# A two-layer transformer kernel with top-2 experts: two of the four halves of the tokens dispatched by token instead of by expert slot

### What does this kernel compute?

```python
x = hidden_states.reshape(-1, h)
logits = x @ Wr.T + br
topk_vals, topk_idx = jax.lax.top_k(logits, 2)
topk_w = jax.nn.softmax(topk_vals, axis=-1)
out = jnp.zeros_like(x)
for e in range(8):
    cw = jnp.sum(topk_w * (topk_idx == e), axis=-1)
    y = gelu(x @ W1[e].T + b1[e]) @ W2[e].T + b2[e]      # 128 -> 512 -> 128
    out = out + cw[:, None] * y
z = out + x
z = (z - mean(z)) * rsqrt(var(z) + LN_EPS) * ln_w + ln_b
...
x = x + gb * z
```

### What was edited?

The second half of layer 0 and the first half of layer 1 are dispatched by token (`BY_TOKEN`). For these, the slot of each pair is computed directly, 16 indirect DMAs write token rows to their slots (two for each of eight tiles of tokens), the chunks of one, three or four blocks are loaded and stored by plain DMAs, and 16 indirect DMAs fetch each token's two results, which are weighted in `combine`. The other two halves keep gather and scatter.

The diff holds more than this. `PLAN` is written anew: each entry now has one place behind a unit's up projection, and `down`, `keep_y`, `turn_x`, `shared_cols` and the rest are written out in it, so that a down projection may come later than two units behind. Subtracting the mean and multiplying by rstd moves from VectorE to ScalarE (`x_hat`, `normalise`, `x2_hat`, `z_hat`, for which GpSimd computes `shift` too), and so does the copy of the high half of h. The stats and modulation of groups 2 and 3 of layer 0 get buffers of their own and are issued in the prologue.

```diff
+BY_TOKEN = ((0, 1), (1, 0))
...
+            def fill_slots():
+                sp.wait_ge(sem("consts"), 1)
+                sp.dma_start(xslot.rearrange("(b p) d -> p b d", p=P), ident[:, :].unsqueeze(1).broadcast_to([P, NB, D])
+                             ).then_inc(sem("slots_filled"), 16)
+
+            def x_load(l, h, i):
+                ck, n = chunk_no(l, h, i), in_chunk(i)
+                sp.wait_ge(sem(f"spread{l}{h}"), 32 * HT)
+                sp.wait_ge(sem("xsT"), ck - 1)
+                src = xslot[i * P:(i + n) * P, :].rearrange("(b p) d -> p b d", p=P)
+                sp.dma_start(xrow[:, ck % 2 * CH:ck % 2 * CH + n, 0:D], src).then_inc(xs_in(ck), 16)
+
+            def y_store(l, h, i):
+                ck, n = chunk_no(l, h, i), in_chunk(i)
+                sp.wait_ge(sem("y_kept"), ck + 1)
+                dst = yslot[(l, h)][(i + 1 - n) * P:(i + 1) * P, :].rearrange("(b p) d -> p b d", p=P)
+                sp.dma_start(dst, ysb[:, ck % 2 * CH:ck % 2 * CH + n, :]).then_inc(y_out(ck), 16)
...
+            def spread(l, h, t):
+                if t == 0:
+                    pool.wait_ge(sem("x_at"), nth_half(l, h))
+                    pool.wait_ge(sem("h2_split"), nth(l, 2 * h + 1))
+                    if (l, h) == BY_TOKEN[0]:
+                        pool.wait_ge(sem("slots_filled"), 16)
+                    else:
+                        for ck in last_chunks(*BY_TOKEN[0]):
+                            pool.wait_ge(xs_in(ck), landed(ck))
+                for k in range(2):
+                    at = x_at[:, h, k * HT + t:k * HT + t + 1]
+                    O.indirect_dma_start(out=xslot, out_offset=bass.IndirectOffsetOnAxis(ap=at, axis=0), in_=hrow[:, h, t, 0:D],
+                                         in_offset=None).then_inc(sem(f"spread{l}{h}"), 16)
+
+            def y_pick(l, g, t):
+                p, h = g % 2, g // 2
+                if t == 0:
+                    if p == 0:
+                        for ck in last_chunks(l, h):
+                            pool.wait_ge(y_out(ck), landed(ck))
+                    pool.wait_ge(sem("x_ffn"), (2 if l else 0) + p + 1)
+                for k in range(2):
+                    at = x_at[:, h, k * HT + p * TT + t:k * HT + p * TT + t + 1]
+                    O.indirect_dma_start(out=yg[:, p, k, t, :], out_offset=None, in_=yslot[(l, h)],
+                                         in_offset=bass.IndirectOffsetOnAxis(ap=at, axis=0)).then_inc(yg_in(l, g), 16)
...
+                if (l, h) in BY_TOKEN:
+                    link(V.tensor_scalar(block_f[:, :], first_b[:, :], float(P), None, ALU.mult))
+                    V.tensor_tensor(x_at[:, h, 0:n], block_f[:, :], rank_f[:, :], ALU.add).then_inc(sem("x_at"), 1)
+                    return
...
+                if by_token(ck):
+                    V.tensor_copy(ysb[:, ck % 2 * CH:ck % 2 * CH + n, :].rearrange("p b d -> p (b d)"), pY[:, 0:n * P]
+                                  ).then_inc(sem("y_kept"), 1)
+                    return
...
+                if (l, h) in BY_TOKEN:
+                    weight = [[hrow[:, h, p * TT + t, D + k:D + k + 1] for t in range(TT)] for k in range(2)]
+                    for t in range(TT):
+                        last = V.tensor_scalar(y0[:, t, :], y0[:, t, :], weight[0][t], None, ALU.mult)
+                    link(last)
+                    for t in range(TT):
+                        last = V.scalar_tensor_tensor(out=y0[:, t:t + 1, :], in0=y1[:, t:t + 1, :], scalar=weight[1][t],
+                                                      in1=y0[:, t:t + 1, :], op0=ALU.mult, op1=ALU.add)
+                    link(last)
+                else:
+                    link(V.tensor_tensor(y0, y0, y1, ALU.add))
...
+            def normed(o, src, p):
+                for t in range(TT):
+                    last = S.activation(o[:, t, :], src[:, t, :], ACT.Identity, bias=shift[p][:, t:t + 1], scale=rstd[p][:, t:t + 1])
+                return last
...
-            def modulate(l, g, o, scale, shift, done):
-                p = g % 2
-                for t in range(TT):
-                    last = V.scalar_tensor_tensor(out=o[:, t:t + 1, :], in0=X[:, g * TT + t:g * TT + t + 1, :],
-                                                  scalar=mv[p][:, t, 0:1], in1=row(l, g, scale, t),
-                                                  op0=ALU.subtract, op1=ALU.mult)
-                link(last)
-                for t in range(TT):
-                    last = V.scalar_tensor_tensor(out=o[:, t:t + 1, :], in0=o[:, t:t + 1, :], scalar=rstd[p][:, t:t + 1],
-                                                  in1=row(l, g, shift, t), op0=ALU.mult, op1=ALU.add)
-                last.then_inc(sem(done), 1)
+            def modulate(l, g, h, scale, shift, done):
+                h = by_batch(h)
+                link(V.tensor_tensor(h, h, rowg(l, g, scale), ALU.mult))
+                V.tensor_tensor(h, h, rowg(l, g, shift), ALU.add).then_inc(sem(done), 1)
...
                         pool.wait_ge(sem(name + "_mv"), nth(l, g))
+                        O.tensor_tensor(shift[p][:, :], mv[p][:, :, 0], minus1[:, :], ALU.mult).then_inc(sem("pool_chain"), 1)
+                        chain[0] += 1
                         link(O.tensor_tensor(veps[p][:, :], mv[p][:, :, 1], eps[:, which, :], ALU.add))
-                        O.tensor_tensor(rstd[p][:, :], veps[p][:, :], neghalf[:, :], ALU.pow).then_inc(sem(name + "_rstd"), 1)
+                        link(O.tensor_tensor(rstd[p][:, :], veps[p][:, :], neghalf[:, :], ALU.pow))
+                        O.tensor_tensor(shift[p][:, :], shift[p][:, :], rstd[p][:, :], ALU.mult).then_inc(sem(name + "_rstd"), 1)
```

More of the change, by code:

```diff
@@ L361, in build @@
         rstd = [sb(f"rstd{p}", [P, TT]) for p in range(2)]
+        shift = [sb(f"shift{p}", [P, TT]) for p in range(2)]
+        minus1 = sb("minus1", [P, TT])
         hn = [sb(f"hn{p}", [P, TT, D]) for p in range(2)]
@@ L408, in build @@
         rows_dram = nc.dram_tensor("rows_dram", [B, (NR0 + NR1) * D], F32, kind="Internal").ap()
+        xslot = nc.dram_tensor("xslot", [SLOTS, D], F32, kind="Internal").ap()
+        yslot = {lh: nc.dram_tensor(f"yslot{lh[0]}{lh[1]}", [SLOTS, D], F32, kind="Internal").ap() for lh in BY_TOKEN}
         xtok = [[nc.dram_tensor(f"xtok{l}{h}", [HT * P, D + 2], F32, kind="Internal").ap() for h in range(2)] for l in range(2)]
@@ L437, in build @@
         h16 = [flat(bufc[p], 3 * T, [T], F16) for p in range(2)]
+        own = 11 * TT
+        st6 += [flat(w1_free, D + n * own, [TT, 6]) for n in range(2)]
+        mv += [flat(w1_free, D + n * own + 6 * TT, [TT, 2]) for n in range(2)]
+        veps += [flat(w1_free, D + n * own + 8 * TT, [TT]) for n in range(2)]
+        rstd += [flat(w1_free, D + n * own + 9 * TT, [TT]) for n in range(2)]
+        shift += [flat(w1_free, D + n * own + 10 * TT, [TT]) for n in range(2)]
+        h_tok += [yg[:, p, 0, :, :] for p in range(2)]
+        hn += [yg[:, p, 1, :, :] for p in range(2)]
         qT = [flat(bufq[p], 0, [T]) for p in range(2)]
@@ L495, in b1, with home @@
             return 4 + w * FC + c
+        def home(l, g):
+            return g if l == 0 else g % 2
         def nth(l, g):
@@ L536, in ends_chunk, with by_token, landed, xs_in @@
             return PLACE[i] == in_chunk(i) - 1
-        def y_done(ck):
-            return 16 * sum(SIZES[c % NCH] for c in range(ck % 2, ck + 1, 2))
+        def by_token(ck):
+            return divmod(ck // NCH, 2) in BY_TOKEN
+        def landed(ck):
+            return 16 * sum(1 if by_token(c) else SIZES[c % NCH] for c in range(ck % 2, ck + 1, 2) if by_token(c) == by_token(ck))
+        def xs_in(ck):
+            return sem(f"xs_loaded{ck % 2}" if by_token(ck) else f"xs_in{ck % 2}")
+        def y_out(ck):
+            return sem(f"y_stored{ck % 2}" if by_token(ck) else f"y_out{ck % 2}")
+        def yg_in(l, g):
+            return sem(f"yg_picked{g % 2}" if (l, g // 2) in BY_TOKEN else f"yg_in{g % 2}")
+        def last_chunks(l, h):
+            return chunk_no(l, h, NB - 1) - 1, chunk_no(l, h, NB - 1)
+        def nth_weighed(ck):
+            return sum(not by_token(c) for c in range(ck + 1))
+        def nth_inverted(l, h):
+            return sum(divmod(n, 2) not in BY_TOKEN for n in range(nth_half(l, h)))
+        def yg_done(l, h):
+            kind = (l, h) in BY_TOKEN
+            return (32 * TT if kind else 32) * sum((divmod(n, 2) in BY_TOKEN) == kind for n in range(nth_half(l, h)))
         def mod_bank(k):
@@ L560, in do, with unit_call @@
                     steps[name](*args)
+            def unit_call(name, u):
+                kind = "_" + units[u][0] if name == "down" else ""
+                do(name + kind, u, *units[u][1:])
             plan = {}
-            for u, place, calls in PLAN:
-                plan[(u, place)] = [(name, *map(int, args)) for name, *args in (c.split() for c in calls.split(", "))]
-            def at(u, place):
```

(202 more changed lines are left out.)

44 lines of the change are left out of this document (19 added, 25 removed), and 426 rows, old and new, of the table PLAN.

### What did one profiled run look like?

One profiled execution on the slowest core, in us unless ns is written; L12 is line 12 of the kernel. 1 busy time (PEld: TensorE's weight loads), 2 busy tenths in 40 slices (PEclk: granted clock), 3 DMA queues, 4 the chain that ended last, 5 costly groups with the idle time before them and its releaser, 6 DMA issues.

```text
span 491.1 us, 9851 instructions
## 1 busy us (share of the span) xinstructions
PE 355.9 (72%) x2994; PEld 287.3 (59%) x2994; DVE 254.5 (52%) x965; ACT 203.5 (41%) x565; POOL 224.9 (46%) x259
## 2 busy tenths in 40 slices
PE   6384404887686549769999888988877739888970
PEld 3163303786676548639995344978776417676740
DVE  4999978568290229523587884329670104121123
ACT  2143213734352204546954355664343213444530
POOL 8202028637355577733154566052554744544350
PEclk9688555899798758989999998998898958989995
DMA  8744373421361151120002411010311142112004
GB/s 247 278 180 128 104 223 87 143 65 39 57 193 41 37 139 30 39 28 23 8 22 77 108 23 44 7 40 2 56 55 34 54 121 66 36 33 36 24 33 133
DMA packets 28112, 37.97 MB, mean 77 GB/s; under 512 B 4520, under 2 KB 17288, under 8 KB 28064
## 3 DMA queue, kind: packets, MB, share of 16 engines
q1 hardware_dynamic: 22176, 25.18, 16.3%
q0 software_dynamic: 5888, 12.16, 11.2%
HBM read 28.08 MB, written 9.25 MB: 76 GB/s over the span
## 4 chain that ended last, share of the span: by engine, by line
PE 47%; DVE 13%; issue 11%; another core or an unknown queue 10%; POOL 7%; DMA 5%; ACT 5%; ACTq 1%; SPq 0%; POOLq 0%; DVEq 0%
PE pY L697 17%; PE pH L697 15%; PE pA L697 12%; POOL ytok L1620 3%; ACT g L1109 3%; POOL xrow L1612 2%; DMA xtok<-hrow 2%; PE pT L911 2%; DMA xrow<-xtok,x_at 2%; PE pA L701 1%; POOL rstd L1573 1%; DVE st L1146 1%; DVE ysb L1498 1%; DMA yg<-ytok 1%
## 5 line engine op out<-in xcount | busy, mean ns | idle before, releaser
L1109 ACT ACTIVATE g<-pH,vecs 128x128 f32<-128x128 f32 x368 | 104.4, 373 | 150.3 <-remote 72.5
L1620 POOL DMA_INDIRECT ytok<-ysb,y_at x92 | 94.2, 1024 | 130.0 <-DVE ysb L1498 108.6
L1612 POOL DMA_INDIRECT xrow<-xtok,x_at x92 | 91.9, 999 | 77.6 <-issue 24.8
L697 PE MATMUL pY<-w,g 128*128 x736 | 112.4, 299 | 12.3 <-ACT g L1109 6.4
L697 PEld LDWEIGHTS pY<-w,g 128*128 128x128 f32 x736 | 100.1, 208 | 20.5 <-issue 17.5
L697 PE MATMUL pH<-xsT,w 128*128 128x128 f16 x1104 | 90.9, 234 | 10.6 <-issue 9.1
L697 PEld LDWEIGHTS pH<-xsT,w 128*128 x1104 | 76.3, 106 | 20.6 <-issue 17.6
L1498 DVE TENSOR_SCALAR ysb<-pY,wt 128x128 f32<-128x128 f32 x92 | 26.3, 344 | 85.2 <-PE pY L697 57.2
L911 PE MATMUL pT<-ident,xrow 128*128 128x128 f16 x184 | 17.3, 241 | 29.6 <-DMA xrow<-xtok,x_at 29.4
L697 PE MATMUL pH<-xT,w 128*128 128x512 f16 x96 | 26.6, 387 | 10.7 <-ACT g L1109 8.6
L1117 ACT ACTIVATE g<-pH,vecs 128x512 f32<-128x512 f32 x32 | 22.1, 690 | 29.0 <-PE pH L697 15.7
(11 more groups left out here) (213 smaller groups left out, 543.7 us busy)
## 6 DMA issues: line engine op xcount, KB each, us to landing
stage<-in_w SPq DMA_DIRECT2D x18, 256.0 KB
w<-in_w SPq DMA_DIRECT2D x18, 256.0 KB, 6.8
yg<-ytok SPq DMA_DIRECT2D x16, 256.0 KB
rows<-rows_dram SPq DMA_DIRECT2D x2, 1536.0 KB, 8.2
rows<-rows_dram SPq DMA_DIRECT2D x2, 1280.0 KB, 6.7
xtok<-hrow SPq DMA_DIRECT2D x8, 260.0 KB, 7.2
xrow<-xtok,x_at POOLq DMA_INDIRECT x92
ytok<-ysb,y_at POOLq DMA_INDIRECT x92
```

The source lines that it names most:

```text
L697: return nc.tensor.matmul(o, w, x, start=start, stop=stop)
L1109: last = S.activation(tc(g32[:, u % GR, :], c), tc(pH[u % 2], c), ACT.Gelu, bias=vecs[:, bass.ds(e * FC + b1(l * NE, c), 1)], scale=1.0 / ...
L1612: O.indirect_dma_start(out=xrow[:, ck % 2 * CH + PLACE[i], :], out_offset=None, in_=xtok[l][h], in_offset=bass.IndirectOffsetOnAxis(ap=x_a ...
L1620: O.indirect_dma_start(out=ytok[l][h], out_offset=bass.IndirectOffsetOnAxis(ap=y_at[:, h, i:i + 1], axis=0), in_=ysb[:, ck % 2 * CH + PLAC ...
```

### How long did it take before?

| | before |
|---|---|
| median of 3 runs | 491.29 us (486.77 to 495.45) |
| profiled execution | 492.83 us, span 491.1 us |
| mean granted TensorE clock | 0.867 |
| TensorE busy | 355.9 us, 72% |
| VectorE busy | 254.5 us, 52% |
| ScalarE busy | 203.5 us, 41% |
| GpSimd busy | 224.9 us, 46% |

### What did the forecast say?

TensorE was taken to fill the span but often starve, so only its idle time could be won: 491.3 - 14 - 6 - 7 + 4 = 468 us, range 447 to 490.

### What happened to the run time?

New time over old: 1.0627, so slower.

The kernel after takes 519.83 us (median of 10 runs, 518.39 to 523.51) against 490.98 us for the kernel before (10 runs, 485.22 to 499.58): a ratio of 1.0627, 95% interval 1.0583 to 1.0672. The prediction was 468 us.

The account below looks back on a forecast made before the run.

Parts of the forecast that it names:

- the 4 us charged for what the change adds: At each changed half, 16 scatters before its first block and 16 gathers behind its last, mostly hidden: 4 us added.
- the 28 indirect DMAs fewer: On GpSimd's queue, 32 scatters and 32 gathers replace 46 and 46: some 28 us of GpSimd, mostly beside TensorE.
- The wait of 29.4 us for gathered rows, of which 14 us were to be won: TensorE's six waits for gathered rows; the first and last half's keep the old way, so 14 us come off.
- The 6 us off the prologue: Normalising moves from VectorE, busy 34.80 of 40 us in 40-80 us, to ScalarE, busy 8.04: 6 us off.
- The 7 us for freed down projections and a shorter queue: Between 120 and 440 us, freed down projection order and fewer GpSimd transfers give 7 us, a judgement, not a count.
- The way to the other side, 503 us: Scatters and gathers behind the last block show at both halves, about 32 us against 20 won; slower by over 2%: 0.12.

### Why was the prediction wrong?

The prediction was 468 us, with 447 to 490 as its range; the kernel after takes 519.83 us against 490.98. The main cause is that indirect DMAs which GpSimd issues in a row, less than 1 us apart, can hold TensorE up: the signals of its matmuls come late, and it stands still. The change makes two such rows, one with the 16 scatters of tokens ahead of layer 0's second half, one with the 16 gathers of results behind layer 1's first half. With these 16 gathers loaded plainly by SyncE instead, the kernel took 498.07 us, 22 us less; with all 32 scatters made plain stores, 501.64 us, 18 us less.

- **The step that failed is the 4 us charged for what the change adds.** The prediction held that 16 scatters and 16 gathers for each half would run beside the blocks, with 4 us of them showing. The two runs above took 22 and 18 us off by taking the DMAs off GpSimd's queue. Added to the kernel before, 16 gathers that nobody reads cost 15.6 us (507.89 against 492.26 us). And 11 gathers added to the kernel after in a stretch where GpSimd was otherwise idle, which no compute engine waited for, lost 10.1 us between the units 39 and 42 beside them (18.3 instead of 8.2 us) and made the kernel 10.8 us longer (530.62 against 519.83 us, from different rounds). That is about 1 us of the end for each DMA in the two runs that add some.
- **The fewer DMAs on GpSimd were read as its own time.** The prediction took the 28 indirect DMAs fewer as 28 us of GpSimd that run mostly beside TensorE. The count did fall, from 184 to 156. How they stand changed as well: the longest rows of the kernel before (DMAs less than 1 us apart) have 16, 10 and 10 DMAs, those of the kernel after 20, 18 and 12.
- **Not every row costs, and the runs do not show why.** During the row of 12, behind layer 0's second half, TensorE was busy for 12.56 of 15.30 us, where it was busy for 10.4 of 22.3 us during the row of 18 with layer 1's gathers. And taking layer 1's 16 scatters off the queue, which stand in rows of at most 6, gained nothing (units 24 to 84 took 205.8 us, 202.9 with them).
- **The wait of 29.4 us for gathered rows, of which 14 us were to be won, did go, and the end did not move with it.** TensorE's wait for gathered rows fell from 29.4 to 4.4 us. TensorE stood still instead without a releaser that the profile knows: 24.6 us ahead of the down projections, 1.0 before.
- **The 6 us off the prologue, for normalising moved to ScalarE, are not shown.** VectorE's busy time in 40 to 80 us fell from 34.80 to 29.64 us, but the gelu of unit 12 of 124 ended at 129.9 us in the kernel after, and at 133.8 and 129.9 us in two executions of programs that are the kernel before up to there.
- **The 7 us for freed down projections and a shorter queue did not come.** The last half, whose dispatch the change left as it was, lost most. Of the 124 units of expert work, counted from 0, its units 90 to 93 took 23.6 us beside the 16 gathers of results, and 5.7 us with these loaded plainly (7.1 in the kernel before). Its units 105 to 114 took 34.2 us, 17.7 in the kernel before, beside a row of 11 scatters and gathers that the new plan puts together. With that row broken up beside the plain loads they took 24.6 us, but the median stayed (495.41 against 498.07 us): other units took longer, where the moved gathers made a row of 8.
- **The way to the other side, 503 us, had named the scatters and gathers, with a wrong reason and too small a size.** It supposed that they show because blocks wait for their data. The last half's blocks wait for nothing that the 16 gathers of results bring, and are held all the same.

Three things stay open. The runs show that TensorE's signals come late while a row lasts, not by what way GpSimd's work reaches TensorE. Whether pauses alone would do was not settled: spread over 24 units, the 16 gathers of results still cost nearly the same (515.72 us), as they had lengthened other rows to 8 and 15 DMAs. And no run takes the 16 gathers and the 32 scatters off GpSimd's queue together, so what the rest of the change is worth, the new plan with its late down projections above all, is not measured.

The page "SBUF — State Buffer" of the Trainium skill, under "Who interferes with whom", says that a DMA never contends with a compute engine, the ports being apart. The run with 11 added gathers says otherwise of the time: units 39 to 42 took 10.1 us longer beside them, whatever the path, and the measurement decides.

### What carries over to other kernels?

Before adding indirect DMAs on GpSimd, look at how they will stand. Less than 1 us apart, rows of 11, 18 and 20 cost this kernel 10, 22 and 18 us, while at a row of 12 TensorE lost little; so read TensorE's busy time at the row. Plain DMAs on SyncE's queue in the same number did not do this. Idle time named "issue" on TensorE and "remote" on ScalarE and VectorE at once, ending 2 to 5 us behind a row on GpSimd, is its sign. A queue's busy share falling says little when what is left of it stands closer together.

### What did the runs show of the hardware?

- While GpSimd issued indirect DMAs at 1.25 to 1.27 us each (0.95 to 0.97 us long, 0.30 apart) without a pause, the semaphores that TensorE's matmuls raise arrived late and one at a time. In the kernel after, beside the row from 395.0 to 417.3 us, matmuls with modelled ends at 399.66, 400.87 and 401.54 us raised theirs at 404.92, 411.95 and 420.42 us, the last 3.1 us behind the row.
- The start of such a row did no visible harm. With the 11 extra gathers, a row from 211.5 to 225.0 us, the first late signal is that of a matmul that ended at 214.50 us (it came at 220.03), and TensorE itself first stood still at 218.08 us. The hold, the stretch in which TensorE stands still or works singly, ended 2.3 us after the last DMA there, and 1.7 us (the row of 17 that the kernel with plain scatters has at 379.9 to 400.9 us) to 4.9 us (the row of 32 in the kernel before with 16 gathers added) at other rows.
- Within the hold, matmuls of which eight take 1.11 us elsewhere came singly, 0.7 us or a multiple of it apart, as in this stretch of the kernel after:

```profile
148.06 0.55 PE L676 MATMUL pY<-w,g 128*128 x1
149.46 0.37 PE L676 MATMUL pY<-w,g 128*128 x1 [0.84 <-issue]
150.17 0.57 PE L676 MATMUL pY<-w,g 128*128 x1 [0.35 <-issue]
151.58 0.37 PE L676 MATMUL pY<-w,g 128*128 x1 [0.84 <-issue]
```

- The granted clock falls behind it: 0.66 on average in the 10 us of the hold with the 11 extra gathers, 1.00 in the 10 us before and after it. It went to the lower of its two levels at 223.1 us, 5 us after TensorE first stood still, so the fall came behind the hold.
- The page "Perfetto Trace Analysis" of the Trainium skill, under "DMA Instruction — SWDGE (GPSIMD)", says that the end which the profile gives such a DMA is the end of writing its descriptors, not of the data's move. The trace agrees: the last scatter of the kernel before ends at 477.30 us on GpSimd, and its chain of waits has the data landing until 479.84 us (477.61 + 2.23).
